# Transposing one tile ahead of the projection and the gate product in the mixing stage

## The edit

TensorE's order in the loop over the tiles becomes: transposes of l + 1, projection of l + 5, gate product of l. The transposes of tile 0 move ahead of the loop, and the last tile of the last round has none to make. The instructions, their sizes and the order on the other engines stay as they are.

```diff
                 def body(n, more):
                     for l in range(BODY):
-                        transposes(n, l)
+                        if l + 1 < BODY:
+                            transposes(n, l + 1)
+                        elif more:
+                            transposes(n + 1, 0)
                         if l + LEAD < BODY:
                             project(n, l + LEAD)
                         elif more:
                             project(n + 1, l + LEAD - BODY)
                         gate(n, l)
 
                 for l in range(LEAD):
                     project(0, l)
+                transposes(0, 0)
                 with pe.Fori(0, NT // BODY - 1) as n:
                     body(n, True)
                 body(NT // BODY - 1, False)
```

## The program it belongs to

```python
x = x + ga * _L0_attn_ref(h, L0_attn_Wq, L0_attn_Wk, L0_attn_Wv, L0_attn_Wo)   # o @ Wo.T, per token
h = _layernorm(x, axis=-1) * (1 + cb) + sb
...
scores = xf @ gate_w.T + gate_b + bias            # xf is h, 4096 tokens x 512
top_scores, top_idx = jax.lax.top_k(scores, 2)    # of 8 experts
```

## The kernel as it stood

| | before |
|---|---|
| median of 3 runs | 2017.24 us (2015.94 to 2017.76) |
| profiled execution | 2011.23 us, span 2009.5 us |
| TensorE (PE) busy | 1882.4 us, 94% |
| VectorE (DVE) busy | 1477.5 us, 74% |
| ScalarE (ACT) busy | 1245.9 us, 62% |
| mean granted TensorE clock | 0.964 of full speed |
| gate products of the mixing stage (L948) | first starts at 1357.5 us, last at 1512.3 us |

### Profiler output for the unedited kernel

One profiled execution on the slowest core, in us unless ns is written; L12 is line 12 of the kernel. 1 busy time (PEld: TensorE's weight loads), 2 busy tenths in 40 slices (PEclk: granted clock), 3 DMA queues, 4 the chain that ended last, 5 costly groups with the idle time before them and its releaser, 6 DMA issues. The chain is left out here.

```text
span 2009.5 us, 48582 instructions
## 1 busy us (share of the span) xinstructions
PE 1882.4 (94%) x17507; PEld 1364.0 (68%) x17508; DVE 1477.5 (74%) x3315; ACT 1245.9 (62%) x2388; POOL 315.6 (16%) x360
## 2 busy tenths in 40 slices
PE   6899899999999999999999999989983699999996
PEld 3455588888888888888888888855552455555553
DVE  3433388888888888888888888847886466666665
ACT  3334499999999999999999999931113322222221
POOL 0100000200000000000000000010000245544553
PEclk9899899999999999999999999999985799999998
DMA  8464313121122131312221312127757155545543
GB/s 284 155 195 144 94 43 101 41 63 36 46 52 52 31 72 31 73 31 52 52 52 31 73 29 64 40 89 235 231 177 223 45 93 93 94 93 96 92 90 63
DMA packets 118602, 183.10 MB, mean 91 GB/s; under 512 B 19544, under 2 KB 70744, under 8 KB 115616
## 3 DMA queue, kind: packets, MB, share of 16 engines
q1 hardware_dynamic: 76896, 94.31, 17.7%
q0 software_dynamic: 20768, 48.33, 11.9%
q10 hardware_dynamic: 20736, 37.76, 5.1%
HBM read 115.31 MB, written 65.03 MB: 90 GB/s over the span
## 5 line engine op out<-in xcount | busy, mean ns | idle before, releaser
L807 PE MATMUL a_t<-a_idn,a_xs 128*128 128x128 f32 x4352 | 630.7, 277 | 3.9 <-ACT a_pt L746 2.0
L730 ACT ACTIVATE a_xs<-a_xs,a_mn 128x1664 f32<-128x1664 f32 (+15 forms) x512 | 613.5, 1200 | 9.2 <-DVE a_mn L681 5.8
L681 DVE CUSTOM_DVE_ANT_0 a_xs<-a_s,a_dist 128x1024 f32<-128x1024 f32 (+7 forms) x512 | 497.9, 983 | 101.6 <-PE a_s L782 99.1
L807 PEld LDWEIGHTS a_t<-a_idn,a_xs 128*128 128x128 f32 x4352 | 495.0, 141 | 108.8 <-issue 49.0
L746 ACT ACTIVATE a_pt<-a_t 128x512 f32<-128x512 f32 x704 | 409.0, 595 | 83.8 <-PE a_t L807 78.6
L782 PE MATMUL a_s<-a_kp,a_qp 128*128 128x512 f32 (+3 forms) x1280 | 447.3, 415 | 8.1 <-DVE a_mn L681 3.5
L691 DVE COPY a_pt<-a_t 128x512 f32<-128x512 f32 x384 | 264.3, 688 | 58.0 <-PE a_t L807 55.9
L819 PE MATMUL a_o<-a_pt,v_all 128*32 128x128 f32 x8704 | 290.9, 275 | 0.0
L819 PEld LDWEIGHTS a_o<-a_pt,v_all 128*32 128x32 f32 x8704 | 221.9, 109 | 61.6 <-issue 47.0
L782 PEld LDWEIGHTS a_s<-a_kp,a_qp 128*128 128x128 f32 x1280 | 205.1, 192 | 26.6 <-DVE a_mn L681 21.3
L681 DVE CUSTOM_DVE_ANT_0 a_xs<-a_s,a_dist,a_mn 128x1024 f32<-128x1024 f32 (+7 forms) x256 | 207.1, 809 | 1.1 <-PE a_s L782 1.0
(11 more groups left out here) (149 smaller groups left out, 1571.2 us busy)
## 6 DMA issues: line engine op xcount, KB each, us to landing
a_qp<-q_dram SPq DMA_DIRECT2D x256, 128.0 KB, 3.3
g_wo<-x SPq DMA_DIRECT2D x32, 256.0 KB, 4.7
q_dram<-p_hi ACTq DMA_DIRECT2D x32, 256.0 KB, 2.6
q_dram<-p_lo ACTq DMA_DIRECT2D x32, 256.0 KB, 3.8
a_kp<-k_dram SPq DMA_DIRECT2D x32, 256.0 KB, 6.3
o_dram<-a_os POOLq DMA_DIRECT2D x128, 64.0 KB, 1.8
g_ot<-o_dram SPq DMA_DIRECT2D x32, 256.0 KB, 3.7
g_xt<-x SPq DMA_DIRECT2D x32, 256.0 KB, 2.7
```

The lines of the kernel that those rows point to most:

```text
L681: nc.vector.tensor_tensor_reduce(out=xs[:, n % XR, r, row:row + b - a], in0=sp_ps[hs % 2][:, 0:b - a], in1=dst[:, off + a:off + b], scale= ...
L730: nc.scalar.activation(xs[:, n % XR, r, a:b], xs[:, n % XR, r, a:b], ACT.Exp, scale=-1.0, bias=mn[:, n % XR, r, 1 + small:2 + small], accu ...
L807: last = nc.tensor.transpose(bank(n, b)[:, r * P:(r + 1) * P], xs[:, n % XR, r, b * P:(b + 1) * P], idn[:])
```

## Measured

Change in run time: +2.6%.

| | before | after |
|---|---|---|
| median | 2017.46 us (2015.94 to 2017.76, 4 runs) | 2070.70 us (2066.96 to 2071.57, 4 runs) |
| ratio | | 1.0263, 95% interval 1.0248 to 1.0278 |
| profiled execution | 2011.23 us, span 2009.5 us | 2071.57 us, span 2069.8 us |
| mean granted TensorE clock | 0.964 | 0.952 |
| first transposes of the stage to its last gate product | 1354.03 to 1512.3 us: 158.3 us | 1360.06 to 1571.5 us: 211.4 us |

The change makes the kernel 53.2 us slower, and the mixing stage alone grew by 53.1 us. The two profiled executions differ by 60.3 us, since the one of the kernel before was 4.7 to 6.5 us faster than its other runs; 6.0 us of that difference lie ahead of the stage, whose first transposes start at 1360.06 instead of 1354.03 us, in code that the change doesn't touch.

A forecast was written before the change was run, and what follows sets the result against it. VectorE was taken to set the mixing stage's pace. A ring through VectorE and TensorE adds 2.5 us a pair, 33 us over about 13 pairs, plus about 2 us: +35 us, 2052 us; predicted 2053 us, range 2042 to 2082.

The forecast's parts named there:

- the ring: Mixing stage: second choice, residuals, deviation, norm(2u+2), its transposes, projection, gate product 2u+1, second choice again; 13.1 us a pair, 2.5 more.
- VectorE sets the pace in this stage: Mixing stage before the change: VectorE bounds each pair at 10.58 us, while TensorE needs about 9.6 us.
- the 9.6 us or so that the prediction gave TensorE for a pair: Mixing stage before the change: 10.58 us a pair, including TensorE's 0.98 us wait for VectorE's normalised tile.
- The ring takes 8.0 us on VectorE from the second choice to the next transposes, and 4.9 us on TensorE behind them: Mixing stage: 8.02 us, then 4.88 us to the gate product's end with a projection between, plus some 0.2 us of semaphore.
- 13.1 us a pair: Mixing stage after the change: a pair of tiles takes 13.1 us instead of 10.58, 2.5 us more.
- 33 us for 13 pairs: Mixing stage: about 13 of the 16 pairs still have a projection between transposes and gate product, costing 33 us.
- The last pairs add about 2 us: End of the mixing stage: the last pairs, at a lower clock (0.78 on average in 1484 to 1504 us), add about 2 us.
- a risk to some pairs: TensorE, idle 3.5 of each 13.1 us, may lose its clock; 4.88 us doubles, up to 5 us a pair more.
- a mean of 0.78 in a stretch of 20 us where TensorE was busy for 12.70 us: Kernel before, 1484 to 1504 us: granted TensorE clock, cited as evidence that more idle time may lower the clock.
- The prediction's way to the other side: Early transposes hide ScalarE's copy, returning TensorE's 7.1 us of waits, giving 2010 us; faster had chance 0.03.

## Looking back

### Why the prediction was right, and which of its terms was too small

The main cause. VectorE works on pairs of tiles, pair u being tiles 2u and 2u + 1. It normalises tile 2u + 2 only after the choice of experts for tile 2u - 1, and the change put the transposes of tile 2u + 2, and a projection behind them, ahead of the gate product of tile 2u + 1, for which VectorE's next choice waits. Two engines that had overlapped now take turns. Over the whole stage VectorE's wait for the gate product went from 4.2 to 56.1 us in total, TensorE's wait for the normalised tile from 9.1 to 45.4 us, and a pair of tiles from 10.32 to 14.87 us. That is the ring; the lower clock that its waits brought is the second part of the loss, 22 of 53 us, and is told below. Moving only these transposes ahead gave the whole loss (2070.55 us against 2015.69 us before); moving only those of a pair's second tile ahead gave none (2015.93 us); and with the gate product ahead of the projection the loss was gone (2014.05 us), although all transposes stayed one tile ahead.

"VectorE sets the pace in this stage": right for most of it. From 1392 us on TensorE waits for the normalised tile in every pair. Before that it doesn't: two pairs of the kernel before, from 1363.43 to 1382.30 us, took 9.43 and 9.44 us with TensorE busy throughout. That is the 9.6 us or so that the prediction gave TensorE for a pair. With TensorE's order changed but the ring kept short, a pair takes 10.43 us on average, nearly the 10.32 us of before. VectorE's pace would also explain why no order of TensorE's work made the kernel clearly faster: the best was 0.9990 of the time before, with an interval that ends at 1.0000. No run made VectorE itself faster, so this part is read from the traces and not tested.

"The ring takes 8.0 us on VectorE from the second choice to the next transposes, and 4.9 us on TensorE behind them": right. In the run that held TensorE's clock at 1.00 with added products, one pair went from its first tile's transposes at 1442.68 us to VectorE's second choice at 1447.60 us, 4.92 us, and from there to the next pair's transposes at 1455.62 us, 8.02 us. The forecast was 13.1 us a pair; this one took 12.94 us, and the mean of 11 pairs was 12.77 us, 2.45 us above the 10.32 us of before. From the transposes of tile 4 to those of tile 28, 12 pairs, it took 152.6 us instead of 123.1 us: 29.6 us more, most of the 33.3 us by which that run is above the kernel before. The prediction had 33 us for 13 pairs.

"The last pairs add about 2 us": they added nothing. Two gate products late in the stage, of tiles 27 and 29, still wait behind the next pair's transposes, but with no projection between. From the transposes of tile 28 to the last gate product it took 1571.5 - 1555.52 = 16.0 us instead of 1512.3 - 1495.92 = 16.4 us.

The step that was mis-sized is the clock. The prediction saw that TensorE would stand idle for 3.5 us of each pair, and that the projection behind the wait, being in the ring, would pass any slowing on. But it counted this as a risk to some pairs, and put nothing for it into the sum. It happened in every one of the 11 pairs looked at: the time from the first to the second tile's transposes, 4.74 us at a granted clock of 1.00, was 6.24 to 7.73 us at a mean clock of 0.61 to 0.75, and 6.84 us on average. That is 2.1 us a pair, 23 us in 11 pairs. Filling the waits with products gave back 2070.7 - 2049.0 = 21.7 us. So the loss of 53.2 us is about 31 us of ring at the higher clock and 22 us of clock: the stage took 158.3 us before, 211.4 us after, and 1547.8 - 1358.35 = 189.5 us with the waits filled. The clock's part is rather too small in this sum, since the first of the added products stand where TensorE had nothing to wait for, and the start of the stage, up to tile 4, became 2.5 us longer with them (20.5 instead of 18.05 us); between the transposes of tile 4 and tile 28 they gave back 177.4 - 152.6 = 24.8 us. The forecast of 2053 us left the second part out, and was 18 us too low. The measured time lies inside the range, which the prediction had drawn longer upward for this very danger.

The evidence taken for the clock was of the wrong kind: a mean of 0.78 in a stretch of 20 us where TensorE was busy for 12.70 us. The two halves of that stretch differ:

```profile
1484.00:1494.00 10.00, 7.28 (x37) 4.56 (x35) 8.51 (x31) 1.49 (x4) 0.00 (x0) 1.00 0.28 105
1494.00:1504.00 10.00, 5.43 (x27) 4.54 (x27) 8.52 (x31) 1.28 (x3) 0.00 (x0) 0.56 0.32 119
```

The mean mixes 1.00 with 0.56 and says nothing about a steady pattern of long work and one wait of some 3 us. The share of busy time doesn't tell either: the first half is busy for 7.28 of 10 us at clock 1.00, and the ring as forecast would be for 9.6 of 13.1 us, which is the same 73%.

The Trainium skill, on the page "TensorE: Matmul & The Clock Gate" under "HAM oscillation — how this bites in real kernels", describes a kernel in which TensorE waits for a transfer once in each step of its loop, loses its clock in the wait and starts each step at the lower one. The changed kernel's trace agrees, with a wait for VectorE in the transfer's place: the clock is 0.50 from 1437.33 to 1443.33 us, behind a wait of 2.97 us, and eight matmuls take 6.18 instead of 3.60 us. It differs in another round, where the wait of 2.77 us before 1452.69 us is wholly at clock 1.00 and the clock falls only within the work behind it.

The prediction's way to the other side was that the early transposes hide ScalarE's copy and give TensorE's 7.1 us of waits for it back, if the ring doesn't close. The ring did close, and costs far more than that. The waits for that copy are gone from the trace, but all 7.1 us of them had lain in the last pairs, after 1493 us, and that end of the stage became only 0.4 us shorter (16.0 instead of 16.4 us from the transposes of tile 28 on). VectorE had waited for its gate product there for only 2.6 us in all, so most of TensorE's waits had held up little.

How busy TensorE is says little here. Its busy time rose from 1882.4 to 1909.7 us with the same matmuls, mostly because the 256 matmuls of the projection took 691 instead of 599 ns on average; with the added products it is 1920.9 us, in a kernel 21.7 us faster. The Trainium skill says under "Performance Expectations" of its page "Trainium Kernel Development and Optimization" that matmul busy time is a bad measure of how close a kernel is to its limit; these three numbers agree with that, though the page's reason is that matmuls are pipelined, and here it is slower matmuls and added ones.

### What to carry to other kernels

Before an engine's work is moved ahead of something else, ask what the moved work waits for, and whether that, on its own engine, stands behind a wait for what it now goes ahead of: then the two engines take turns, and the price per round is the sum of the whole ring less the old pace. If the move is wanted all the same, take the long work that nobody in the ring needs (here the projection) out from between. And a new wait on TensorE once a round, of the 2.8 to 4 us seen here, has to be priced with the clock from the start, for every round, above all where the work behind the wait is in the ring.

### What the runs showed of the hardware

Waits of 2.77 to 3.97 us, once in 14.1 to 16.5 us and with TensorE otherwise busy, were enough to have the lower clock level behind each of the 11 waits looked at (mean clock 0.61 to 0.75 in the 6.2 to 7.7 us of work behind each). Waits of 0.98 to 1.43 us in the kernel before, at the same place, left it at 1.00. The fall can come after TensorE has resumed its work: a wait of 2.77 us was wholly at clock 1.00, and the next 6.43 us of unbroken matmuls had a mean of 0.73. So the slow matmuls have to be looked for behind a wait, not in it. And work with no use can pay: 2.8 us of added products a pair, put into the wait, made the changed kernel 21.7 us faster.
